# Post-norm decoder, 12 stages on one core: unwaiting launch, three ring banks, and two moved steps in the last cross attention

## The chip, the cores and the metric

The kernel runs on one core of one Trainium2 chip. The metric is the device time of one execution in microseconds (us). The profile is one execution, recorded by the hardware profiler. Its engines are TensorE (PE, with its weight loads as PEld), VectorE (DVE), ScalarE (ACT), GpSimd (POOL) and SyncE (SP), which issues all the transfers. Each engine works through its own list of instructions in order; between engines there are only semaphores.

## The reference, cut to what matters

x has 8 batches of 256 tokens of 256 features; the context has the same shape. Four layers of three sublayers each follow one another, all with the normalisation behind the sum:

```python
x = _layernorm(x + _L0_attn_ref(x, ...))          # l0a: 16 heads of 64, 4 key heads, tanh cap, causal
x = _layernorm(x + _L0_xattn_ref(x, ctx, ...))    # l0x
x = _layernorm(x + _L0_ffn_ref(x, ...))           # l0f
x = _layernorm(x + _L1_attn_ref(x, ...))          # l1a: 16 heads of 64, keys and values by way of rank 128
...                                               # l1x, l1f, l2a, l2x, l2f, l3a
x = _layernorm(x + _L3_xattn_ref(x, ctx, ...))    # l3x: 16 heads of 16, softmax over the HEADS (axis=1)
x = _layernorm(x + _L3_ffn_ref(x, ...))           # l3f
```

In l3x the softmax runs over the 16 heads at each pair of query and key:

```python
energy = jnp.einsum('bhqd,bhkd->bhqk', Q, K) / scale
energy = jnp.where(mask == 0, NEG_INF, energy)
attention = jax.nn.softmax(energy, axis=1)
x = jnp.einsum('bhqk,bhkd->bhqd', attention, V)
```

## The kernel before

The residual x stays in SBUF for the whole kernel (`core.x`, 16 tiles of 128 tokens), and so do the context (`core.ctx_t`), the identity for transposes and the table of the causal mask. Each of the twelve stages is one block with one list of instructions per engine, and a barrier of the engines stands between two blocks. SP loads the weights of the next stage into one of two arenas at the head of each stage (`prefetch`).

`load_stage` is the launch, a block of its own ahead of l0a. SP issues x, identity, causal table, context and then the four weights of l0a (wq and wo 1,024 KB each, wk and wv 256 KB each; x and context 2,048 KB each, causal table 256 KB, identity 64 KB), and waits until the first four have landed. The block of l0a opens behind the barrier, and its TensorE and VectorE begin with a wait for all four weights.

`attention64_stage` is l0a and l1a. It works on 8 batches, each in 8 periods, one per pair of heads: in period t TensorE computes the scores of pair t (`scores`), the product of probabilities and values of pair t - 3 (`values`), the transposes of the probabilities of pair t - 2 (`turn`), and then the tasks that are due in this period (`run_task`): turning x, projecting the next batch (q, k, v; `lat` is the rank-128 latent of l1a), and the output projection y of the batch before. Periods come from a table in `Attn64`: in l1a, k0, k1, q1 stand in period 2, k2, v0, q2 in period 5, k3, v1, v2 in period 6. The tasks share a ring of two PSUM banks, in the order of the table. A task waits for the one that had its bank last (`free`), whose result ScalarE, for y VectorE, has taken. ScalarE in a period: cap of the scores (l0a only), copy of the output of pair t - 3 (`take_out`), copy of half of the turned probabilities of pair t - 2 (`take_turned`), exponentials of pair t (`exps`), and last the copies of the period's tasks (`take`). The output has two banks, `ps_o`, by turns; the product of pair g waits for the turned probabilities of g and for the output copy of g - 2.

`l3_cross_stage` is l3x, in turns of four quarters each: turn m has the first scores of batch m, the final scores and exponentials of batch m - 1, the probabilities and values of batch m - 2, the output projection and residual sum of batch m - 3, and the preparation of batch m + 1. The x of batch m + 1 is turned into the one bank `ring` (`turn_x`), ScalarE copies it out (`take_x`), and behind that the bank goes to the value projection (`project_v`), then to the output projection (`output`). ScalarE in quarter 0, in this order: exponentials of the quarter, then the reciprocal of the sum over heads as the exponential of the negative logarithm (each with a table load of its own), then `take_x`. VectorE: `reduce_group` (maximum over heads, sums), `normalise` (needs that reciprocal), and `add`, the residual sum, at the end of quarter 1. The first lines of TensorE in a quarter of l3x:

```python
less_top(m, par, t)
if t == 0 and of_batch(m, -1):
    ring_free(m, "xt")
    pe.wait_ge(x_brought, m + 1)
    turn_x(xb)
if t == 1 and of_batch(m, 3):
    output(m)
```

`values` and then, in quarter 0, `project_v` end the quarter.

## Time and profile before

| | |
|---|---|
| time, median of 3 | 3430.99 us (3428.94 to 3438.53) |
| profiled execution, its own time | 3438.46 us |
| span of the profiled execution | 3436.7 us |
| mean granted clock of TensorE | 0.884 |
| TensorE busy, of the span | 2788.8 us, 81% |
| VectorE busy | 1815.3 us, 53% |
| ScalarE busy | 1329.4 us, 39% |
| GpSimd busy | 297.9 us, 9% |

The stages follow one another, so a share over the whole span says little about one of them; the views below are cut by stage (l0a from 15.4 to 346 us, l1a from 943 to 1328, l3x from 2977 to 3336). A granted clock of 1.00 is the full clock of TensorE, 0.50 the lower of its two levels. Ends of matmuls are modelled, since matmuls are pipelined.

### The profile page before, as it was taken

How to read it: one execution, taken by the hardware profiler on the slowest of the kernel's cores; microseconds unless marked ns; L12 is line 12 of the kernel's file. 1: busy time of each engine (PE TensorE's matmuls, PEld its weight loads, DVE VectorE, ACT ScalarE, POOL GpSimd, SP SyncE). 2: the span in 40 equal slices, each digit the busy share in tenths (PEclk: the TensorE clock that was granted, in tenths of full speed). 3: DMA queues.
4: the chain of work that ended last, by engine and by line, in shares of the span. 5: the costliest groups of instructions: out<-in, count | busy, mean ns of one | idle time of the engine just before them, and what ended most of it. 6: DMA issues, size and time to landing. Idle time of an engine off the chain costs nothing. (4 is left out here: it accounts for less than half of the span.)

```text
span 3436.7 us, 60320 instructions
## 1 busy us (share of the span) xinstructions
PE 2788.8 (81%) x21084; PEld 2000.1 (58%) x21176; DVE 1815.3 (53%) x5841; ACT 1329.4 (39%) x3034; POOL 297.9 (9%) x328
## 2 busy tenths in 40 slices
PE   6999898696689998984877878982899789788865
PEld 4776565596566665652555655651677566545532
DVE  2556455302345555557886774555223356567764
ACT  4776443121256654542112534540222133344432
POOL 0000210000000001000001001113000120111010
PEclk9999999555799999996888989995999999889985
DMA  2000200122200000001001000000000000000000
GB/s 96 1 0 1 70 19 0 74 98 98 89 18 1 0 0 28 1 0 39 0 0 43 1 1 9 0 13 21 28 27 26 1 14 0 7 10 7 6 1 25
DMA packets 25963, 75.00 MB, mean 22 GB/s; under 512 B 11067, under 2 KB 12354, under 8 KB 21062
## 3 DMA queue, kind: packets, MB, share of 16 engines
q1 hardware_dynamic: 25798, 72.89, 5.9%
q8 instruction: 93, 1.52, 0.2%
q14 instruction: 72, 0.59, 0.1%
HBM read 70.78 MB, written 2.10 MB: 21 GB/s over the span
## 5 line engine op out<-in xcount | busy, mean ns | idle before, releaser
L2550 DVE SCALAR_TENSOR_TENSOR x_res<-l2f_ps_y,l2f_by_e,x_res 128x256 f32<-128x256 f32 x128 | 56.0, 479 | 235.4 <-PE l2f_ps_y L2406 235.4
L1293 DVE CUSTOM_DVE_ANT_0 l1a_s_sb<-l1a_ps_s,causal 128x128 f32<-128x128 f32 (+1 forms) x256 | 76.0, 353 | 134.9 <-PE l1a_ps_s L1147 134.8
L819 DVE CUSTOM_DVE_ANT_0 l0x_masked<-l0x_pair,l0x_table 128x256 f32<-128x256 f32 x256 | 90.8, 420 | 61.5 <-PE l0x_pair L539 60.9
L819 DVE CUSTOM_DVE_ANT_0 l1x_masked<-l1x_pair,l1x_table 128x256 f32<-128x256 f32 x256 | 90.7, 420 | 59.3 <-PE l1x_pair L539 58.9
L1283 DVE TENSOR_TENSOR l0a_s_sb<-l0a_s_sb,causal 128x512 f32<-128x512 f32 x64 | 44.8, 699 | 136.9 <-ACT l0a_s_sb L1224 136.9
L1238 ACT ACTIVATE l1a_p_sb<-l1a_s_sb,l1a_row_min 128x128 f32<-128x128 f32 (+1 forms) x256 | 112.5, 443 | 0.2
L2920 ACT ACTIVATE l3x_e<-l3x_pair 128x1024 f32<-128x1024 f32 x64 | 62.5, 1021 | 118.9 <-PE l3x_pair L2821 118.9
L2406 PE MATMUL l2f_ps_y<-l2f_out_part,l2f_put 128*128 128x256 bf16 x768 | 89.7, 280 | 7.2 <-POOLq L2332 4.9
L823 DVE TENSOR_REDUCE l2x_peak<-l2x_pair 128x4 f32<-128x1024 f32 x64 | 75.4, 1221 | 37.4 <-PE l2x_pair L539 36.1
L2371 PE MATMUL l2f_ps_x<-l2f_pick,l2f_x_part 128*128 128x256 bf16 x768 | 88.1, 278 | 8.0 <-DVEq L2543 8.0
L2791 PE MATMUL l3x_pair<-l3x_qz,l3x_kz 32*128 32x256 f32 x1024 | 81.1, 427 | 15.8 <-DVE arena L2958 7.1
L2958 DVE TENSOR_TENSOR arena<-l3x_pair,arena 128x1024 f32<-128x1024 f32 x56 | 68.6, 1225 | 45.4 <-PE l3x_pair L2791 32.1
L1236 ACT ACTIVATE l0a_p_sb<-l0a_s_sb 128x128 f32<-128x128 f32 (+1 forms) x256 | 89.0, 352 | 3.3 <-DVE l0a_s_sb L1283 2.4
L819 DVE CUSTOM_DVE_ANT_0 l3a_masked<-l3a_pair,l3a_table 128x128 f32<-128x128 f32 (+1 forms) x256 | 73.7, 353 | 30.6 <-PE l3a_pair L539 30.2
L2371 PEld LDWEIGHTS l2f_ps_x<-l2f_pick,l2f_x_part 128*128 128x128 bf16 x768 | 76.0, 100 | 20.5 <-issue 10.6
L2406 PEld LDWEIGHTS l2f_ps_y<-l2f_out_part,l2f_put 128*128 128x128 bf16 x768 | 75.7, 100 | 20.8 <-POOLq L2332 5.3
L758 ACT ACTIVATE l0x_pt<-l0x_pair 128x1024 f32<-128x1024 f32 x64 | 62.0, 1021 | 60.8 <-PE l0x_pair L592 60.8
L758 ACT ACTIVATE l1x_pt<-l1x_pair 128x1024 f32<-128x1024 f32 x64 | 62.0, 1021 | 55.2 <-PE l1x_pair L592 54.2
L1115 PE MATMUL l0a_ring<-l0a_xt,arena 128*128 128x256 f32 x320 | 79.5, 395 | 4.1 <-ACT l0a_xt L1205 4.1
L2111 PE MATMUL l1f_ps_y<-l1f_wt_dn,l1f_ht 128*128 128x256 f32 x192 | 66.0, 501 | 17.0 <-ACT l1f_ht L2143 17.0
L3011 DVE TENSOR_TENSOR l3x_e<-l3x_e,l3x_share 128x1024 f32<-128x1024 f32 x64 | 78.4, 1266 | 2.6
L1625 PE MATMUL l0f_bank<-l0f_slots,l0f_w 128*128 x384 | 76.0, 378 | 3.5 <-ACT l0f_slots L1794 1.6
(746 smaller groups left out, 7037.1 us busy)
## 6 DMA issues: line engine op xcount, KB each, us to landing
l0f_w<-in_l0f_w_first SPq DMA_DIRECT2D x16, 1024.0 KB, 6.6
l0f_w<-in_l0f_w_second SPq DMA_DIRECT2D x8, 1024.0 KB, 5.9
l2f_wd<-in_l2f_wd SPq DMA_DIRECT2D x8, 768.0 KB
arena<-in_l0f_w_slot SPq DMA_DIRECT2D x2, 2048.0 KB, 7.8
arena<-in_l2f_wu SPq DMA_DIRECT2D x4, 682.0 KB
arena<-in_l2a_rpb SPq DMA_DIRECT2D x1, 2144.0 KB
l2a_rpb_t<-in_l2a_rpb_t SPq DMA_DIRECT2D x1, 2144.0 KB, 9.2
x_res<-in_x_tiles SPq DMA_DIRECT2D x1, 2048.0 KB, 7.5
```

Of the source, the lines that this page charges most:

```text
L758: act.activation(pt[tt % 2][:, 2 * half:2 * half + 2, :], src[:, :, 0:a.t_width], ACT.Exp).then_inc(exp_done, 1)
L819: last = dve.tensor_tensor_reduce(masked[:, 2 * half + j, cols], src[:, j, cols], tab, 1.0, -3e38, ALU.add, ALU.max, peak[t % 2][:, i, at: ...
L823: last = dve.tensor_reduce(at, src[:, :, :].rearrange("p j (i s) -> p j i s", i=QT), AX.X, ALU.max)
L1115: mm = pe.matmul(out[:, j, :], weight[:, f, (c + j) * P:(c + j + 1) * P], xt[:, f, :], start=f == 0, stop=f == FC - 1)
L1236: last = act.activation(to, src, ACT.Exp, scale=a.softcap, accum_out=total)
L1238: last = act.activation(to, src, ACT.Exp, scale=-1.0, bias=row_min[:, t % RING, j, i:i + 1], accum_out=total)
L1293: last = dve.tensor_tensor_reduce(s_sb[t % 2][:, j, cols], ps_s[j][:, cols], core.causal[:, i, 0:KEYS[i]], 1.0, 3e38, ALU.add, ALU.min, ro ...
L1625: mm = pe.matmul(ps_h[c % 2][:, 0:w], w1[j][:, f, c * P:(c + 1) * P], src(f, e), start=f == 0, stop=f == FC - 1)
L2371: mm = pe.matmul(ps_x[:, f, :], x_part[:, i, t, f * P:(f + 1) * P], pick[j][:, t, :], start=t == 0 and i == 0, stop=t == NT - 1 and i == 2)
L2406: mm = pe.matmul(ps_y[k % 2][:, i, :], put[j][:, 2 * k + i, s, :], out_part[:, n, s, :], start=s == 0 and n == 0, stop=s == ST - 1 and n == 2)
L2791: mm = pe.matmul(out[:, k * S:(k + 1) * S], kz[par][rows, c, k * P:(k + 1) * P], qz[par][rows, c, h, :], start=k == 0 or kind == "s", stop ...
L3011: dve.tensor_tensor(p, p, share[at][:, :].unsqueeze(1).to_broadcast([P, 2, WIDE]), ALU.mult).then_inc(prob_done, 1)
```

## The change

In the launch the first two tiles of x and the identity come first, then the weights, then the rest, with three semaphores instead of one and no wait of SP. l0a's TensorE waits for the first part ahead of its transposes and for the weights ahead of the second task; VectorE and GpSimd wait for the rest; SP waits for the context at the end of its list. Both 64-wide attentions get three ring banks, and the output goes down to one, so that it is still eight banks. In l3x `take_x` moves ahead of the logarithm, and `add` to the head of quarter 2.

```diff
--- before.py
+++ after.py
@@ -110,16 +110,17 @@
 def load_stage(core, first):
 
     nc = core.nc
-    loaded = core.ctx.enter_context(nc.semaphore("load_done"))
+    loaded = {n: core.ctx.enter_context(nc.semaphore(f"{n}_loaded")) for n in ("first", "rest", "ctx_t")}
+    core.loaded = loaded
     with nc.Block() as block:
         @block.sync
         def _(sp):
-            sp.dma_start(core.x[:, :, :], core.dram["x_tiles"]).then_inc(loaded, 16)
-            sp.dma_start(core.ident[:, :], core.dram["ident"]).then_inc(loaded, 16)
-            sp.dma_start(core.causal[:, :, :], core.dram["causal"]).then_inc(loaded, 16)
-            sp.dma_start(core.ctx_t[:, :, :], core.dram["ctx_t"]).then_inc(loaded, 16)
+            sp.dma_start(core.x[:, 0:QT, :], core.dram["x_tiles"][:, 0:QT, :]).then_inc(loaded["first"], 16)
+            sp.dma_start(core.ident[:, :], core.dram["ident"]).then_inc(loaded["first"], 16)
             prefetch(core, sp, first, 0)
-            sp.wait_ge(loaded, 64)
+            sp.dma_start(core.causal[:, :, :], core.dram["causal"]).then_inc(loaded["rest"], 16)
+            sp.dma_start(core.x[:, QT:NT, :], core.dram["x_tiles"][:, QT:NT, :]).then_inc(loaded["rest"], 16)
+            sp.dma_start(core.ctx_t[:, :, :], core.dram["ctx_t"]).then_inc(loaded["ctx_t"], 16)
 
         @block.gpsimd
         def _(pool):
@@ -973,7 +974,7 @@
     NK = a.kv_heads // 2
     WIDTH = P + S
     KEYS, S_AT = (P, S), (0, P)
-    LAG_T, LAG_PV = 2, 3
+    LAG_T, LAG_PV, RINGS = 2, 3, 3
     tasks, BOTH = a.tasks, ("act", "dve")
     with ExitStack() as ctx:
         st = Stage(core, name, ctx)
@@ -993,10 +994,10 @@
         ot = [sb(f"ot{i}", [P, PAIRS, S]) for i in range(2)]
         stats, mv, rstd = sb("stats", [P, NT, 6]), sb("mv", [P, NT, 2]), sb("rstd", [P, NT])
 
-        ring = [ps(f"ring{i}", [P, 2, S]) for i in range(2)]
+        ring = [ps(f"ring{i}", [P, 2, S]) for i in range(RINGS)]
         ps_s = [ps(f"ps_s{j}", [P, 2 * S]) for j in range(2)]
         ps_t = [ps(f"ps_t{j}", [P, 2 * S]) for j in range(2)]
-        ps_o = [ps(f"ps_o{i}", [P, 2, S]) for i in range(2)]
+        ps_o = ps("ps_o", [P, 2, S])
 
         brought, ring_done = sem("brought"), sem("ring_done")
         taken = {e: sem(f"{e}_taken") for e in ("act", "dve")}
@@ -1005,7 +1006,7 @@
         stats_ready, rstd_ready, min_begun = sem("stats_ready"), sem("rstd_ready"), sem("min_begun")
 
         def bank(n):
-            return ring[tasks.names.index(n) % 2]
+            return ring[tasks.names.index(n) % RINGS]
 
         def batches(eng, batch):
 
@@ -1051,6 +1052,7 @@
             if after:
                 prefetch(core, sp, after, len(core.stages))
             clear_previous(core, sp)
+            sp.wait_ge(core.loaded["ctx_t"], 16)
 
         @block.gpsimd
         def _(pool):
@@ -1061,6 +1063,7 @@
                 pool.tensor_copy(xb[:, :, :], core.x[:, bass.ds(b * QT, QT), :])
                 pool.drain().then_inc(brought, 1)
 
+            pool.wait_ge(core.loaded["rest"], 32)
             for b in range(1, 4):
                 bring(b, b == 1)
             with pool.Fori(4, B) as b:
@@ -1074,12 +1077,12 @@
 
                 if isinstance(b, int) and b < 0:
                     at = tasks.names.index(n)
-                    same = [m for m in tasks.names[:at] if m[0] != "y" and (tasks.names.index(m) - at) % 2 == 0]
+                    same = [m for m in tasks.names[:at] if m[0] != "y" and (tasks.names.index(m) - at) % RINGS == 0]
                     if same:
                         pe.wait_ge(taken["act"], tasks.after_task(b, same[-1], ("act",)))
                     return
                 at = tasks.names.index(n)
-                same = [m for i, m in enumerate(tasks.names[:at]) if (i - at) % 2 == 0 and (before if m[0] == "y" else after)]
+                same = [m for i, m in enumerate(tasks.names[:at]) if (i - at) % RINGS == 0 and (before if m[0] == "y" else after)]
                 if same:
                     eng = "dve" if same[-1][0] == "y" else "act"
                     pe.wait_ge(taken[eng], tasks.after_task(b, same[-1], (eng,)))
@@ -1157,12 +1160,12 @@
                     pe.wait_ge(taken["act"], tasks.before(b, ("act",)))
                 pe.wait_ge(pt_act, g + 1)
                 pe.wait_ge(pt_dve, g + 1)
-                wait_past(pe, o_taken, g - 1)
+                wait_past(pe, o_taken, g)
                 for j in range(2):
                     head = 2 * (n // REP) + j
                     for k in range(QT):
                         low, at = (0, 0) if k == 0 else (P, S)
-                        mm = pe.matmul(ps_o[n % 2][j * D:(j + 1) * D, 0, low:S], v[pp][:, k, head, :],
+                        mm = pe.matmul(ps_o[j * D:(j + 1) * D, 0, low:S], v[pp][:, k, head, :],
                                        pt[n % 2][:, j, at:at + S - low], start=k == 0, stop=k == QT - 1)
                 mm.then_inc(pv_done, 1)
 
@@ -1190,8 +1193,10 @@
                     for n in due(b, t, before, after):
                         run_task(b, par, n, before, after)
 
-            pe.wait_ge(w_loaded, w_n)
+            pe.wait_ge(core.loaded["first"], 32)
             for n in due(-1, 0, False, True):
+                if n == tasks.names[1]:
+                    pe.wait_ge(w_loaded, w_n)
                 run_task(-1, 1, n, False, True)
             batches(pe, batch)
 
@@ -1253,7 +1258,7 @@
                     return
                 g, n, pp = found
                 act.wait_ge(pv_done, g + 1)
-                act.activation(ot[pp][:, n, :], ps_o[n % 2][:, 0, :], ACT.Copy).then_inc(o_taken, 1)
+                act.activation(ot[pp][:, n, :], ps_o[:, 0, :], ACT.Copy).then_inc(o_taken, 1)
 
             def batch(b, par, before, after):
                 for t in range(PAIRS):
@@ -1338,7 +1343,7 @@
                     for n in due(b, t, before, False):
                         add(b, int(n[1]))
 
-            dve.wait_ge(w_loaded, w_n)
+            dve.wait_ge(core.loaded["rest"], 32)
             batches(dve, batch)
             aggregate(dve, stats, mv, stats_ready, range(NT - QT, NT))
             normalise_tiles(dve, core, mv, rstd, rstd_ready, 2, range(NT - QT, NT))
@@ -2934,14 +2939,14 @@
                     if t == 1 and of_batch(m, 1):
                         take_v(m, par)
                     exps(m, par, t)
+                    if t == 0 and of_batch(m, -1):
+                        take_x(m + 1)
                     if t == 0 and of_batch(m, 2):
                         act.wait_ge(total_ready, m - 1)
                         act.activation(total[:, :], total[:, :], ACT.Ln)
                         act.drain()
                         act.activation(total[:, :], total[:, :], ACT.Exp, scale=-1.0)
                         act.drain().then_inc(share_ready, 1)
-                    if t == 0 and of_batch(m, -1):
-                        take_x(m + 1)
                     if t >= 2 and of_batch(m, -1):
                         take_kq(m + 1, 1 - par, t - 2, ring)
 
@@ -3021,12 +3026,12 @@
 
             def turn(m, par):
                 for t in range(GROUPS):
+                    if t == 2 and of_batch(m, 3):
+                        add(m)
                     reduce_group(m, par, t)
                     normalise(m, par, t)
                     if known(m) and m == B + 2 and t == 0:
                         normalise_tiles(dve, core, mv, rstd, rstd_ready, 1, range(NT - 6))
-                    if t == 1 and of_batch(m, 3):
-                        add(m)
                     if known(m) and m == B + 1 and t == 2:
                         aggregate(dve, stats, mv, stats_ready, range(NT - QT))
```

## Rows read from the trace of the kernel before

**Rows 1.** Busy us (x instructions) by engine, granted clock, DMA, stages l0a, l1a, l3x.

```profile
15.40:346.00 330.60, 308.17 (x2082) 230.62 (x2083) 169.60 (x513) 222.83 (x825) 8.27 (x12) 0.99 0.02 9
...
943.00:1328.00 385.00, 348.70 (x2240) 258.25 (x2240) 199.79 (x961) 224.18 (x753) 8.01 (x11) 0.99 0.02 5
...
2977.00:3336.40 359.40, 293.16 (x2178) 175.84 (x2208) 256.03 (x275) 142.22 (x200) 41.42 (x40) 0.89 0.03 7
```

**Rows 2.** DMA issues: times issued, KB, us from issue to landing.

```profile
x_res<-in_x_tiles SPq DMA_DIRECT2D x1, 2048.0 KB, 7.5
```

**Rows 3.** The same stretches view of the launch; last column GB/s.

```profile
0.00:9.00 9.00, 0.00 (x0) 0.00 (x0) 0.00 (x0) 0.00 (x0) 0.79 (x7) 1.00 0.80 297
...
15.40:21.30 5.90, 0.00 (x0) 0.00 (x0) 0.00 (x0) 1.25 (x1) 0.59 (x1) 1.00 1.02 402
```

**Rows 4.** Launch in order: start us, us, what, idle before and its releaser.

```profile
4.39 0.45 SPq L62 DMA_DIRECT2D arena<-in_l0a_wo  x1
...
21.32 1.12 PE L1105 MATMUL l0a_ring<-ident,x_res 128*128 128x128 f32 x4 [21.32 <-DMA arena<-in_l0a_wo]
...
23.12 6.03 PE L1115 MATMUL l0a_ring<-l0a_xt,arena 128*128 128x256 f32 x16 [0.69 <-ACT l0a_xt L1205]
...
35.93 0.69 DVE L1283 TENSOR_TENSOR l0a_s_sb<-l0a_s_sb,causal 128x512 f32<-128x512 f32 x1 [35.93 <-ACT l0a_s_sb L1224]
```

**Rows 5.** Groups by line, l0a: busy us, mean ns, idle before.

```profile
L1115 PE MATMUL l0a_ring<-l0a_xt,arena 128*128 128x256 f32 x264 | 62.4, 379 | 0.0
```

**Rows 6.** Waits in l1a: us in total, times, longest.

```profile
PEld l1a_ring L1115 <- ACT l1a_kt L1213: 21.0, 14, 1.7
...
PE l1a_ring L1115 <- ACT l1a_kt L1213: 15.4, 14, 1.3
PEld l1a_ring L1125 <- ACT l1a_kt L1213: 12.3, 8, 2.0
...
PE l1a_ring L1125 <- ACT l1a_kt L1213: 9.1, 8, 1.6
```

**Rows 7.** TensorE in one batch of l1a, in order of time.

```profile
1084.24 1.99 PE L1115 MATMUL l1a_ring<-l1a_xt,arena 128*128 128x256 f32 x8 [1.08 <-ACT l1a_kt L1213]
```

**Rows 8.** Output copy, turned copy, next product in l0a.

```profile
140.80 0.39 ACT L1256 ACTIVATE l0a_ot<-l0a_ps_o 128x256 f32<-128x256 f32 x1
...
141.59 0.49 ACT L1248 ACTIVATE l0a_pt<-l0a_ps_t 128x384 f32<-128x384 f32 x1 [0.40 <-PE l0a_ps_t L1179]
...
144.07 0.64 PEld L1165 LDWEIGHTS l0a_ps_o<-l0a_pt,l0a_v 128*64 128x64 f32 x8 [0.33 <-issue]
```

**Rows 9.** Waits in l3x, 3000 to 3310 us.

```profile
PE l3x_ring L2772 <- ACT l3x_xt L2882: 6.9, 4, 4.3
```

**Rows 10.** Turn 4 of l3x in order of time; totals of turns 5 to 7.

```profile
3117.59 0.69 DVE L2985 TENSOR_TENSOR l3x_total<-arena 128x512 f32<-128x512 f32 x1
...
3118.70 1.28 ACT L2939 ACT_TABLE_LOAD   x1
...
3122.78 0.60 ACT L2882 ACTIVATE l3x_xt<-l3x_ring 128x512 f32<-128x512 f32 x1 [0.17 <-issue]
...
3123.43 1.81 PE L2772 MATMUL l3x_ring<-arena,l3x_ctv 128*128 128x256 f32 x4 [0.90 <-ACT l3x_xt L2882]
...
3125.11 0.68 DVE L3007 SCALAR_TENSOR_TENSOR l3x_share<-l3x_unif,l3x_total 128x512 f32<-128x512 f32 x1
...
3160.53 0.69 DVE L2985 TENSOR_TENSOR l3x_total<-arena 128x512 f32<-128x512 f32 x1
...
3199.38 0.69 DVE L2985 TENSOR_TENSOR l3x_total<-arena 128x512 f32<-128x512 f32 x1
...
3241.86 0.69 DVE L2985 TENSOR_TENSOR l3x_total<-arena 128x512 f32<-128x512 f32 x1
```

**Rows 11.** Stretches around the projection of turns 4 and 5; clock before DMA.

```profile
3120.00:3135.00 15.00, 12.34 (x54) 7.11 (x56) 7.91 (x7) 6.01 (x10) 2.22 (x2) 0.66 0.07 19
3162.00:3177.00 15.00, 12.27 (x72) 7.44 (x77) 9.09 (x9) 7.39 (x11) 3.52 (x2) 0.89 0.06 17
```

## What is predicted, and why

> **What bounds the kernel now.** I read the busy time of each stage first, because the twelve stages run one after the other and the change touches four places in three of them [rows 1]. In the first stage (l0a) TensorE is busy for 308.2 of 330.6 us, in the fourth (l1a) for 348.7 of 385.0, in the eleventh (l3x) for 293.2 of 359.4 with VectorE at 256.0: l0a and l1a are TensorE's, l3x is shared, with a granted clock of 0.89 where the other two have 0.99. Ahead of l0a lie 21 us in which no matmul runs. The second view is the launch: its transfers [rows 2, 3] and its order in time [rows 4]. The reader is to see that the first transpose stands at 21.32 us and was released by wo, the last weight, although x had landed 7.5 us after its issue; and that the last issue ends at 4.84. The third is what the ring matmuls wait for in l0a and l1a [rows 5, 6, 7], the fourth the output bank [rows 8], the fifth l3x: the one wait that the copy of x causes [rows 9], a turn in order of time [rows 10], and the clock around it [rows 11].
>
> **The change, part by part.**
>
> *Launch.* The order in the queue becomes 256 KB of x, 64 KB of identity, the four weights (2,560 KB), the mask table, the rest of x, the context. SP's wait for everything goes, so the barrier that ends the launch follows the ninth issue: today eight issues end at 4.84, a ninth is one more of the kind that takes 0.45 [rows 4], so about 5.3 us, and with the barrier l0a's block opens at about 6 (my estimate). TensorE then needs only the first two transfers, which at these rates are there before it; its transposes (1.12) and ScalarE's copy end by about 8. From k0 on it needs the weights: 2,880 KB, or 2.95 MB, are ahead. In the present launch 297 GB/s over the first 9 us are 2.67 MB [rows 3]; the missing 0.28 MB at the 402 GB/s of the last stretch of the launch [rows 3] take 0.7 us more. That is 9.7, and up to 1.5 us for the last piece of sixteen engines to land: I take 10.6 (10.0 to 11.2). k0 starts at 23.12 today [rows 4], so **12.5 us** (11.9 to 13.1). Behind it everything shifts together: VectorE's first use of the mask table moves from 35.93 to about 23.4, and mask plus rest of x (5.05 MB in the queue's order, about 15 us) are there by then; so is xb for batch 1, copied after that transfer and wanted later still. SP's new wait for the context at the end of its list has nothing behind it.
>
> *Third ring bank in l0a.* The projections of l0a have no idle time in front of them at all: 264 matmuls, 0.0 us [rows 5]. The bank is worth nothing there.
>
> *Third ring bank in l1a.* Three times a batch three projections come in one period, and the third goes into the bank of the first, which ScalarE can empty only after the period's exponentials. q2 at 1084.24 is an example [rows 7]. The waits of the view are 14 and 8: 24.5 us on the matmul row and 33.3 us on the weight load row [rows 6]. With three banks the third projection takes the bank of a task of the period before, emptied several us earlier (for q2 it is that of y1, for q1 that of q0, for v2 that of q2). A freed event is worth between 24.5 / 22 = 1.11 and 33.3 / 22 = 1.51 us; 1.31 in the middle, because the matmul behind a stall also starts with an empty pipeline. TensorE sets the pace of this stage, and ScalarE (224.2 of 385.0) has room for the shorter period: 22 x 1.31 = **28.9 us** (24.5 to 33.3).
>
> *One output bank instead of two, in both.* The product of pair g now waits for the copy of pair g - 1 rather than g - 2. Behind that wait on TensorE stand the transposes and all projections, so it would be dear. But ScalarE is in order: it copies the output of pair g - 1 and then, in the same period, the turned probabilities of pair g, and the product of g waited for those already. In the example the copy begins at 140.80, the turned copy at 141.59, the next product at 144.07 [rows 8]: the new condition was met 2.9 us earlier. Cost nothing; if that order did not hold, see the rivals.
>
> *Residual sum in l3x.* It moves from the end of quarter 1, behind the normalisation, to the head of quarter 2, ahead of the reduction. Nothing stands between these two places in VectorE's list. The instruction stream is the same, so this edit does nothing: no gain and no loss.
>
> *Copy of turned x in l3x.* Five turns (2 to 6) have both the logarithm and the copy. Today ScalarE ends the exponentials of quarter 0, loads a table (3118.70), takes the logarithm, loads another, takes the exponential, and only then copies x (3122.78); the value projection, whose bank this copy frees, starts at 3123.43 after a wait of 0.90 [rows 10]. Such waits sum to 6.9 us in four turns, the longest of 4.3, in turn 2 [rows 9]. The transposes are long done when the exponentials end, so the copy moves to about 3118.7 and the wait goes. Against it stands 0.60 of copy ahead of the logarithm: the share is ready at about 3123.3 instead of 3122.7 and VectorE comes for it at 3125.11 [rows 10], so it is covered; without that cover it is 0.6 a turn, 3.0 in all. ScalarE's next work follows both in either order.
>
> The projection lies on the loop that paces a turn, since VectorE's residual sum waits for the output projection behind it. And something larger hangs on it. From one total to the next, turn 4 takes 42.94, turn 5 38.85, turn 6 42.48 [rows 10], and over 15 us around the projection turn 4 has a clock of 0.66, turn 5 of 0.89 [rows 11]: in turn 4, where TensorE also waited for the copy, the low one of its two levels (1.2 and 2.4 GHz) lasts longer, and the turn is some 4 us longer. Without the wait I let turns 4 and 6 become like turn 5: 4.09 + 3.63 = 7.7, stall included. Turn 2 gives its 4.3. Turns 3 and 5 have next to no wait and give nothing. **12.0 us.** Lower end: the 6.9 of stalls go, but the low stretches stay, and turns 3 and 5 get the long one as well (2 x 4.1): -1. Upper end: no low stretch is left in any turn. What one costs is (1 - clock) x 15, so 5.1 for turn 4 and, by it, for 2 and 6, and 1.65 for turn 5 and, by it, for 3: 6.9 + 3 x 5.1 + 2 x 1.65 = 25.
>
> The sum is 12.5 + 28.9 + 12.0 = 53.4 us. Against the profiled execution (3438.46, of which 3436.7 is span) that is 3385.1. This execution is nearly the slowest of the times shown (3428.94 to 3438.53, median 3430.99), so a median should lie some 6 lower: **3379 us**.
>
> **The rivals.**
>
> *A. The low clock leaves l3x altogether,* because the wait for the copy is what lets it fall in every turn: with that wait gone, all five stretches go. Turn 4 against turn 5 speaks for it; that turn 5 falls too, with next to no such wait, speaks against it. Time: 25 instead of 12 in l3x, 3366. (The Trainium skill, page "TensorE: Matmul & The Clock Gate", section "Why this matters for your kernels", asks for no idle gaps between bursts of matmuls, since idleness brings the low level back. By that rule this rival would be the forecast; turn 5 agrees with it only as far as the wait for the probabilities, which stays, is such a gap too.)
>
> *B. l3x gives nothing.* The wait for the probabilities ahead of the projection is untouched, and the low stretches come and go with the phase. Time: 3379 + 12 = 3391.
>
> *C. The launch's barrier waits for the transfers anyway,* if the end of a block holds until what SP issued has landed. The trace does not show it, because SP waits by hand. Then the first transpose stays at about 21 and 12.5 us are lost: 3391.5.
>
> *D. The third bank uncovers the next wait:* the third projection of a period starts earlier, but ScalarE's three copies then run into its next period, and TensorE waits there. ScalarE's 224.2 of 385.0 speak against it. Half of the 28.9 lost gives 3393.
>
> *E. Slower: the single output bank.* If the copy of pair g - 1 ended behind the point where the product of g may start, each of 2 x 64 products would wait for the copy (0.39) and a handover like the 0.33 ahead of it today [rows 8]: 128 x 0.72 = 92 us, 3471. It decides from the point at which the copy ends later than the product's start; today 2.9 us are between them.
>
> **How the numbers follow.** The forecast has 0.66, A 0.12, B 0.10, C 0.05, D 0.04, E 0.03. What a measurement tells from no change is about 0.3%, 10 us. A to D are all faster by more; so faster has 0.96, slower 0.03 (E), same 0.01 (C and D and B together). The range takes the terms at their bounds: 13.1 + 33.3 + 25 = 71 off the median gives 3360, 11.9 + 24.5 - 1 = 35 off the profiled time gives 3403; cut to 8 in 10: 3363 to 3400, which holds A to D.
>
> **What the changed profile would show.** First transpose at about 6, k0 at 10 to 11. No wait of l1a's ring matmuls on the copy of k in the periods with three projections, and l1a some 29 us shorter; l0a's length from k0 on the same. In l3x the copy of x straight behind the exponentials, no wait of the value projection for it, turns 4 and 6 under 40 us, VectorE's order unchanged. I am wrong if the first transpose stays behind wo, if the products wait for the output copy, or if l3x keeps its length.

## The result, and the profile after

The changed kernel takes 3377.68 us (median of 4 runs, 3376.63 to 3381.59) against 3430.6 for the kernel before: a ratio of 0.9843, with a 95% interval of 0.9826 to 0.9860. Measured again beside other versions it took 3374.41 (0.9843, 0.9828 to 0.9858). The forecast was 3379, and 3385.1 for the profiled execution, which took 3381.59 (span 3379.9). The sum holds; two of its three terms do not.

The length of a stage is taken here from the end of one stage's normalisation to the end of the next, read to 0.1 us. Between the two profiled executions l0a with its launch is 9.1 us shorter (forecast 12.5), l1a 28.4 (28.9) and l3x 20.1 (12.0). The other nine stages together are 0.8 longer.

First the stretches view of the same three stages after the change, in the columns of [rows 1]: length, busy time of PE, PEld, DVE, ACT and POOL, granted clock, DMA.

```profile
6.30:336.70 330.40, 308.72 (x2081) 230.68 (x2082) 169.35 (x512) 222.65 (x825) 8.11 (x12) 0.99 0.05 21
934.00:1290.60 356.60, 343.27 (x2240) 260.14 (x2240) 199.65 (x960) 223.14 (x753) 7.98 (x11) 0.99 0.02 5
2942.50:3281.80 339.30, 285.71 (x2208) 169.41 (x2208) 257.06 (x274) 141.61 (x200) 43.31 (x40) 0.92 0.03 8
```

In l1a TensorE does the same 2,240 matmuls with 23.0 us less in which none runs (36.3 before, 13.3 now) and 5.4 us less busy time. In l3x busy time falls too, by 7.5 us, although the matmuls are the same (the trace before lacks 30 of their records): the granted clock rose from 0.89 to 0.92.

The launch in order of time, to be held against [rows 4]: start, duration, what, and in brackets the idle time ahead of it and its releaser.

```profile
3.65 1.26 SPq L121 DMA_DIRECT2D causal<-in_causal  x1
...
5.45 0.49 SPq L123 DMA_DIRECT2D ctx_t<-in_ctx_t  x1
...
6.38 1.09 PE L1108 MATMUL l0a_ring<-ident,x_res 128*128 128x128 f32 x4 [6.38 <-PEq L115]
...
12.57 6.72 PE L1118 MATMUL l0a_ring<-l0a_xt,arena 128*128 128x256 f32 x16 [5.11 <-DMA arena<-in_l0a_wo]
...
23.52 1.99 PE L1118 MATMUL l0a_ring<-l0a_xt,arena 128*128 128x256 f32 x8 [0.69 <-ACT l0a_v L1221]
...
27.02 0.69 DVE L1288 TENSOR_TENSOR l0a_s_sb<-l0a_s_sb,causal 128x512 f32<-128x512 f32 x1 [27.02 <-ACT l0a_s_sb L1229]
```

The transposes start at 6.38, as forecast, but k0 at 12.57 and not at 10.6, and VectorE's first mask comes 8.9 us earlier than before (27.02 against 35.93), although k0 comes 10.55 earlier. Of the 1.64 us between the two, 0.69 is a longer run of the sixteen projections of k0 and q0 (6.72 against 6.03 in [rows 4]). The other 0.95 is something new: q1, at 23.52, waits for ScalarE's copy of v0.

What the ring's projections of l1a still wait for on the copy of k, out of the waits view (total us, times, longest); [rows 6] had 14 and 8 such waits:

```profile
PEld l1a_ring L1118 <- ACT l1a_kt L1218: 1.1, 1, 1.1
...
PE l1a_ring L1118 <- ACT l1a_kt L1218: 0.7, 1, 0.7
```

The single output bank, in a period of l0a like that of [rows 8]: the copy at 135.96, the turned copy at 136.75, and the next product at 139.23, released by nothing but its own issue.

```profile
135.96 0.38 ACT L1261 ACTIVATE l0a_ot<-l0a_ps_o 128x256 f32<-128x256 f32 x1
136.75 0.49 ACT L1253 ACTIVATE l0a_pt<-l0a_ps_t 128x384 f32<-128x384 f32 x1 [0.40 <-PE l0a_ps_t L1182]
...
139.23 0.64 PEld L1168 LDWEIGHTS l0a_ps_o<-l0a_pt,l0a_v 128*64 128x64 f32 x8 [0.33 <-issue]
```

Turns 4 and 5 of l3x in order of time (the answer to [rows 10]), from the total that opens each. The copy of x, L2887, now follows the exponentials directly, ahead of the table load of the logarithm.

```profile
3070.77 0.69 DVE L2990 TENSOR_TENSOR l3x_total<-arena 128x512 f32<-128x512 f32 x1
3071.76 0.60 ACT L2887 ACTIVATE l3x_xt<-l3x_ring 128x512 f32<-128x512 f32 x1
3072.38 1.28 ACT L2946 ACT_TABLE_LOAD   x1
...
3074.61 1.09 PE L2848 MATMUL l3x_ps_o<-l3x_e,l3x_v 128*32 128x256 f32 x16 [2.32 <-DVE l3x_e L3016]
3075.64 1.13 PE L2777 MATMUL l3x_ring<-arena,l3x_ctv 128*128 128x256 f32 x4
...
3107.90 0.69 DVE L2990 TENSOR_TENSOR l3x_total<-arena 128x512 f32<-128x512 f32 x1
...
3108.81 0.60 ACT L2887 ACTIVATE l3x_xt<-l3x_ring 128x512 f32<-128x512 f32 x1
...
3111.74 1.96 PE L2848 MATMUL l3x_ps_o<-l3x_e,l3x_v 128*32 128x256 f32 x16 [2.39 <-DVE l3x_e L3016]
...
3151.11 0.69 DVE L2990 TENSOR_TENSOR l3x_total<-arena 128x512 f32<-128x512 f32 x1
```

And the clock around the projection of the same two turns, as in [rows 11]:

```profile
3073.00:3088.00 15.00, 13.39 (x100) 8.19 (x100) 10.93 (x12) 6.68 (x10) 3.38 (x2) 1.00 0.08 19
3110.00:3125.00 15.00, 13.26 (x52) 6.96 (x53) 8.22 (x8) 5.82 (x9) 2.53 (x2) 0.54 0.06 17
```

In both turns the projection follows the product without a wait, and in both TensorE waited 2.3 to 2.4 us for the probabilities just before. In turn 4 the clock stays at 1.00; in turn 5 it falls to the lower level at once (the product takes 1.96 in place of 1.09), and that turn takes 43.21 us (3107.90 to 3151.11) against 37.13 for turn 4. In the kernel before each of turns 2 to 6 had a low stretch, some of them short: the clocks over whole turns are 0.87, 0.96, 0.88, 0.96 and 0.88. Now turn 5 alone has one, and a long one (0.84; the other four turns are at 1.00). Of the wait for the copy little is left; this row, of the weight loads, had 10.3 us before, and the matmul row 6.9 [rows 9]:

```profile
PEld l3x_ring L2777 <- ACT l3x_xt L2887: 0.9, 2, 0.5
```

### The profile page after: what moved, and what is told of

It reads as the page before. It is cut to its first block and busy times, and to the rows that moved or that the text cites. A ratio compares the mean times of both kernels' runs of the same rounds, so it can differ in the third digit from the quotient of the medians.

```text
span 3379.9 us, 60387 instructions
## 1 busy us (share of the span) xinstructions
PE 2786.5 (82%) x21176; PEld 1994.9 (59%) x21176; DVE 1816.4 (54%) x5841; ACT 1327.1 (39%) x3034; POOL 300.0 (9%) x328
## 5 line engine op out<-in xcount | busy, mean ns | idle before, releaser
L824 DVE TENSOR_REDUCE l2x_peak<-l2x_pair 128x4 f32<-128x1024 f32 x64 | 75.4, 1220 | 37.5 <-PE l2x_pair L540 36.1
L2376 PEld LDWEIGHTS l2f_ps_x<-l2f_pick,l2f_x_part 128*128 128x128 bf16 x768 | 75.5, 99 | 20.2 <-issue 10.6
L2963 DVE TENSOR_TENSOR arena<-l3x_pair,arena 128x1024 f32<-128x1024 f32 x56 | 68.6, 1224 | 34.6 <-PE l3x_pair L2796 20.6
## 6 DMA issues: line engine op xcount, KB each, us to landing
ctx_t<-in_ctx_t SPq DMA_DIRECT2D x1, 2048.0 KB, 16.9
```

What stands on the lines that cost most here:

```text
L824: last = dve.tensor_reduce(at, src[:, :, :].rearrange("p j (i s) -> p j i s", i=QT), AX.X, ALU.max)
L2376: mm = pe.matmul(ps_x[:, f, :], x_part[:, i, t, f * P:(f + 1) * P], pick[j][:, t, :], start=t == 0 and i == 0, stop=t == NT - 1 and i == 2)
```

## The experiments

Two tables collect what the profiled executions show. First, how much shorter (-) or longer each of three stages is than in the kernel before, us. Stages that a version does not touch differ by up to 4.5 us from one execution to the next, l3x by about 3, so less than that is no finding in a stage; in l0a what is smaller is read from the launch itself.

| version | l0a with launch | l1a | l3x | time, median | ratio to before (95%) |
|---|---|---|---|---|---|
| changed kernel | -9.1 | -28.4 | -20.1 | 3377.68 | 0.9843 (0.9826 to 0.9860) |
| the same again (g1) | -8.1 | -28.0 | -19.8 | 3374.41 | 0.9843 (0.9828 to 0.9858) |
| launch alone (e1) | -10.2 | +0.2 | -2.9 | 3418.85 | 0.9963 (0.9951 to 0.9976) |
| banks alone (e2) | +1.7 | -28.1 | +1.0 | 3401.83 | 0.9909 (0.9893 to 0.9924) |
| copy of x alone (e3) | +0.1 | +0.8 | -20.1 | 3409.71 | 0.9932 (0.9917 to 0.9947) |
| all but the copy of x (e4) | -9.6 | -27.6 | -3.0 | 3393.93 | 0.9886 (0.9866 to 0.9905) |
| l0a at two and two banks (f1) | -10.9 | -28.1 | -20.1 | 3368.34 | 0.9814 (0.9794 to 0.9834) |
| wk, wq first (f2) | -12.6 | -28.0 | -17.6 | 3369.44 | 0.9814 (0.9794 to 0.9835) |
| projection first (f3) | -8.3 | -27.9 | -37.0 | 3355.22 | 0.9780 (0.9759 to 0.9800) |
| output copy last (f4) | +17.9 | +15.8 | -19.8 | 3444.56 | one run |
| later transfers held (g3) | -10.4 | -28.4 | -20.0 | 3377.80 | 0.9854 (0.9834 to 0.9873) |
| f1, f2 and f3 together (g2) | -13.8 | -27.6 | -37.0 | 3347.95 | 0.9772 (0.9756 to 0.9788) |
| g2, issues behind the barrier (g4) | -14.8 | -28.5 | -33.6 | 3348.34 | 0.9764 (0.9750 to 0.9778) |

Second, turns 2 to 6 of l3x, us, each from one total to the next:

| version | 2 | 3 | 4 | 5 | 6 | sum |
|---|---|---|---|---|---|---|
| before | 40.1 | 38.7 | 42.9 | 38.9 | 42.5 | 203.1 |
| launch alone (e1) | 41.1 | 42.3 | 43.4 | 38.9 | 37.6 | 203.4 |
| all but the copy of x (e4) | 41.1 | 42.3 | 43.4 | 38.9 | 37.6 | 203.4 |
| copy of x alone (e3) | 31.6 | 37.1 | 37.1 | 43.2 | 36.0 | 185.0 |
| changed kernel | 31.6 | 37.1 | 37.1 | 43.2 | 36.0 | 185.0 |
| the same again (g1) | 31.6 | 38.7 | 37.1 | 43.3 | 36.1 | 186.7 |
| projection first (f3) | 31.6 | 34.9 | 35.0 | 34.9 | 34.6 | 170.9 |

**e1, the launch alone:** load_stage and the four waits of SP, POOL, PE and DVE in l0a as in the change, nothing else.

```diff
-            sp.wait_ge(loaded, 64)
...
+            sp.dma_start(core.ctx_t[:, :, :], core.dram["ctx_t"]).then_inc(loaded["ctx_t"], 16)
...
+            pe.wait_ge(core.loaded["first"], 32)
...
```

> Only the launch is changed; the ring, the output banks and the last cross attention stay as before. By the prediction: 12.5 us shorter, first copy of scores' mask at about 23.4. By the profile after: the first projection stands only 10.55 us earlier (12.57 against 23.12) and two projections run 0.7 longer, so 9.9 us shorter, as no third bank makes q1 wait here. A rival, that the 8.9 measured at VectorE's first mask is all that the launch can give and the ring has no part in it: 8.9 or less.

```profile
12.28 5.43 PE L1118 MATMUL l0a_ring<-l0a_xt,arena 128*128 128x256 f32 x16 [5.02 <-DMA arena<-in_l0a_wo]
21.09 1.89 PE L1118 MATMUL l0a_ring<-l0a_xt,arena 128*128 128x256 f32 x8
24.49 0.69 DVE L1288 TENSOR_TENSOR l0a_s_sb<-l0a_s_sb,causal 128x512 f32<-128x512 f32 x1 [24.49 <-ACT l0a_s_sb L1229]
```

l0a ends 10.2 us earlier (9.9 expected by the profile after), and VectorE's first mask comes 11.4 us earlier than before, so the rival of 8.9 or less falls. k0 starts at 12.28, within the scatter of the runs with this launch (11.63 to 13.46 in seven of them); with two ring banks q1, at 21.09, waits for nothing.

**e2, ring and output banks alone.**

```diff
-    LAG_T, LAG_PV = 2, 3
+    LAG_T, LAG_PV, RINGS = 2, 3, 3
...
-        ps_o = [ps(f"ps_o{i}", [P, 2, S]) for i in range(2)]
+        ps_o = ps("ps_o", [P, 2, S])
...
```

> Only the ring (three banks) and the output (one bank) of the two 64-wide attentions are changed. By the prediction: l1a 28.9 us shorter, l0a unchanged, sum 28.9. By the profile after: l1a 28.4 shorter, l0a 0.7 to 0.9 longer, since q1 of the first batch now shares its bank with v0 right ahead of it, sum 27.6. Rival D (ScalarE's copies as the next wait): 14 to 15. Rival E (output bank exposed): 60 us and more slower.

l1a is 28.1 us shorter (28.4 expected). l0a is longer by 1.7, within what this stage scatters, but q1's wait of 0.69 is now there with the old launch too. Rivals D and E fall.

**e3, the copy of x alone, and e4, all but the copy of x.**

```diff
                     exps(m, par, t)
+                    if t == 0 and of_batch(m, -1):
+                        take_x(m + 1)
...
-                    if t == 0 and of_batch(m, -1):
-                        take_x(m + 1)
```

> Only the copy of turned x stands ahead of the logarithm. By the prediction: 12.0 us shorter, one short low stretch of the clock left in turns 3 to 6. If the wait for the copy is what brings the low stretches and the 2.4 us wait for the probabilities alone mostly does not: about 20 us shorter, with no more than one of the five turns 2 to 6 over 40 us. Rival A: 25, no low stretch at all. Rival B (the low stretches go by the phase of the run, not by the wait): 7 or less, and long turns as many as before (three).

> The changed kernel with the copy of turned x put back behind the exponential of the reciprocal; launch, rings and the moved residual sum stay. If the copy gives the gain in l3x: about 20 us slower than the changed kernel, near 3398, with three or more turns over 40 us again. If the 60 us by which the stage starts earlier changed the clock by themselves: near 3378. By the prediction's 12.0: 3390.

With the copy alone l3x is 20.1 us shorter, and turn for turn within 0.1 us the stage of the changed kernel, although it begins 28 us later in the execution: one long turn, the fifth. Without the copy's move and with everything else, l3x keeps its sum of turns (203.4 against 203.1), is 17.1 us longer than in the changed kernel (about 20 expected), and the wait is back:

```profile
PE l3x_ring L2777 <- ACT l3x_xt L2887: 7.0, 4, 4.3
```

So the copy decides how long the turns are in total, and the place of the stage in the execution doesn't (rival B falls). Which turns are long does change from one execution to another: turns 2, 4 and 6 are over 40 us in the kernel before, turns 2, 3 and 4 in e1 and e4, and turn 3 takes 38.7 us in g1, which is the changed kernel once more, against 37.1 in its first profile. e1 and e4 settle the residual sum as well: e4 has it moved and e1 has not, and their turns agree to 0.01 us. Whole times say the same less sharply: the copy is worth 0.7% by e3, 0.4% by e4 against the changed kernel, and e4's runs spread over 17 us.

**f1, l0a back at two ring banks and two output banks.**

```diff
-    LAG_T, LAG_PV, RINGS = 2, 3, 3
+    LAG_T, LAG_PV, RINGS = 2, 3, 3 if a.low_rank else 2
...
+        OUTS = 4 - RINGS
+        ps_o = [ps(f"ps_o{i}", [P, 2, S]) for i in range(OUTS)]
...
```

> The changed kernel with l0a back at two ring banks and two output banks; l1a keeps three and one. If the wait of q1 for the copy of v0 at 23.52 (0.69, 1.09 on the weight load row) is what the third bank costs l0a: that wait is gone, l0a 0.7 to 1.7 us shorter, all else equal, near 3376.5. If the missing part of the launch's gain lies elsewhere: l0a unchanged. If the single output bank cost l0a anything: more than 2 us shorter.

```profile
11.63 5.43 PE L1119 MATMUL l0a_ring<-l0a_xt,arena 128*128 128x256 f32 x16 [4.49 <-DMA arena<-in_l0a_wo]
...
20.45 1.89 PE L1119 MATMUL l0a_ring<-l0a_xt,arena 128*128 128x256 f32 x8
...
23.84 0.69 DVE L1289 TENSOR_TENSOR l0a_s_sb<-l0a_s_sb,causal 128x512 f32<-128x512 f32 x1 [23.84 <-ACT l0a_s_sb L1230]
```

q1's wait is gone. From k0's start to VectorE's first mask, less the duration of k0 and q0, it is 23.84 - 11.63 - 5.43 = 6.78 us; in e1 also 6.78; in the changed kernel 27.02 - 12.57 - 6.72 = 7.73. Up to there the third bank costs l0a 0.95 us. In the length of the stage it can't be seen: from the first mask to the end of l0a the kernel before took 309.3 us, the changed kernel 309.2 and, in g1, 310.3, f1 and e1 310.6. The medians of f1 and f2 lie 8 to 9 us below the changed kernel's, more than their edits explain; the profiled execution of each is the slowest of its five, and the changed kernel was not run beside them, so this stays open.

**f2, wk and wq first, each with a semaphore of its own.**

```diff
-            prefetch(core, sp, first, 0)
+            prefetch(core, sp, first, 0, {n: loaded[n] for n in ("wk", "wq")})
...
-                if n == tasks.names[1]:
+                if not a.low_rank and n in ("k0", "q0"):
+                    pe.wait_ge(core.loaded["w" + n[0]], 16)
+                elif n == tasks.names[1]:
...
```

> The changed kernel with wk and wq first of l0a's weights, each with a semaphore of its own: k0 waits for wk alone, q0 for wq alone, the batches for the rest. If k0's start at 12.57 is set by the landing of the last weight wo: k0 starts at about 7.6 to 8.5 (x, identity and wk are 576 KB), q0 at 11 or so, VectorE's first mask at 22.4 to 23, total 4 to 4.6 us shorter, near 3373.5. If the pieces of all transfers land interleaved, so that wk lands little ahead of wo: k0 at 11 to 12, less than 1.5 us shorter. If the mask table then becomes the next wait: VectorE's first use at 17.5 or later with a DMA as its releaser.

```profile
4.29 1.55 SPq L127 DMA_DIRECT2D x_res<-in_x_tiles  x1
...
7.07 1.09 PE L1113 MATMUL l0a_ring<-ident,x_res 128*128 128x128 f32 x4 [7.07 <-PEq L120]
...
9.07 5.59 PE L1123 MATMUL l0a_ring<-l0a_xt,arena 128*128 128x256 f32 x16 [0.90 <-ACT l0a_xt L1218]
```

k0 starts at 9.07 (7.6 to 8.5 expected), behind the copy of turned x and not behind a weight any more. In this execution one issue of SP took 1.55 us, and the barrier opened at 7.07, where it opened at 6.38 in the changed kernel. l0a is 3.5 us shorter than in the changed kernel (4 to 4.6 expected).

**f3, the value projection of l3x ahead of the product of quarter 0.**

```diff
+                    if t == 0 and of_batch(m, 1):
+                        project_v(m)
                     values(m, par, t)
-                    if t == 0 and of_batch(m, 1):
-                        project_v(m)
```

> The changed kernel with TensorE's value projection of l3x ahead of the product of probabilities and values in quarter 0, so that it fills the wait for the probabilities (2.38 and 2.39 us in turns 3 and 5) that the changed kernel still has. If idle time of TensorE ahead of the projection is what brings the low clock: the long stretch of turn 5 (0.50 to 0.62 over 3110 to 3125) is gone, that turn falls from 43.2 to about 37, and with up to 1.9 us of filled wait in each of seven turns l3x is 6 to 19 us shorter, 3359 to 3372. If the phase decides: some turn keeps a long low stretch and the gain is at most the filled waits, 0 to 13. Slower side: VectorE paces the turns and the product, now 1.3 us later, holds back the sums: 5 to 9 us longer.

Turn 5 in order of time, and the clock over 15 us from its projection on:

```profile
3092.25 1.13 PE L2777 MATMUL l3x_ring<-arena,l3x_ctv 128*128 128x256 f32 x4
...
3095.62 1.09 PE L2848 MATMUL l3x_ps_o<-l3x_e,l3x_v 128*32 128x256 f32 x16
```

```profile
3093.00:3108.00 15.00, 14.87 (x118) 8.50 (x117) 12.62 (x13) 6.41 (x10) 3.39 (x2) 1.00 0.06 17
```

The projection fills the wait, the clock stays at 1.00, and turn 5 takes 34.9 us, less than the 37 expected. All five turns are alike but the first. l3x is 37.0 us shorter than before, 16.9 more than in the changed kernel (6 to 19 expected). What the product of probabilities and values waits for the probabilities, over most of the stage, first in the changed kernel and then in f3:

```profile
PE l3x_ps_o L2848 <- DVE l3x_e L3016: 30.5, 16, 5.1
...
PE l3x_ps_o L2848 <- DVE l3x_e L3016: 20.2, 11, 5.1
```

**f4, the output copy last in ScalarE's period.**

```diff
-                    take_out(b, par, t)
                     take_turned(b, par, t)
...
                         take(b, par, n)
+                    take_out(b, par, t)
```

> The changed kernel with ScalarE's output copy of both 64-wide attentions at the end of its period, behind the copies of the tasks, so that the cover named for the single output bank (the copy of pair g - 1 ahead of the turned copy of pair g) is taken away. By rival E's price: each of 2 x 64 products waits 0.4 to 0.72 us, 50 to 92 us slower than the changed kernel, 3430 to 3470, with waits of the output matmuls on ScalarE's output copy. If the copy is off the path wherever it stands: no change.

```profile
PE l0a_ps_o L1168 <- ACT l0a_ot L1261: 20.9, 37, 1.6
...
PE l1a_ps_o L1168 <- ACT l1a_ot L1261: 36.4, 42, 2.7
```

The two rows are of the middle of each stage, without its ends. l0a is 27.0 and l1a 44.2 us longer than in the changed kernel, 71 together (50 to 92 expected), and the products now wait for the output copy. Rival E's price was real; what keeps the change from paying it is the place of the copy in ScalarE's list.

**g1, g2, g3 and g4.** Run side by side: the changed kernel again, f1 to f3 together, the changed kernel with its later transfers held back, and g2 with three issues moved behind the barrier. The edit of g3, at the head of SP's list in l0a and out of load_stage (g4 has the same without the wait); it also holds back the weights of l0x, which SP issues behind these three:

```diff
+            if not a.low_rank:
+                sp.wait_ge(w_loaded, w_n)
+                sp.dma_start(core.causal[:, :, :], core.dram["causal"]).then_inc(core.loaded["rest"], 16)
+                sp.dma_start(core.x[:, QT:NT, :], core.dram["x_tiles"][:, QT:NT, :]).then_inc(core.loaded["rest"], 16)
+                sp.dma_start(core.ctx_t[:, :, :], core.dram["ctx_t"]).then_inc(core.loaded["ctx_t"], 16)
```

> The changed kernel once more, beside the next three on one chip: 3377 to 3380, k0 between 11.6 and 13.1 as in the runs so far that share its launch.

> The changed kernel with the three edits that were tried singly: two ring and two output banks in l0a, wk and wq first with semaphores of their own, the value projection ahead of the product in l3x. If they are independent (1.8 and 3.5 us in l0a, 16.9 in l3x, by the stages of the profiled runs): 22 us shorter than the changed kernel, 3355 to 3357. If q1's wait is hidden once k0 starts earlier: 20.

> The changed kernel, but mask table, rest of x and context are issued by SP only when l0a's four weights have landed. If the later transfers share the bandwidth with the weights (about 1 MB of them had been moved when wo landed) and so cost the launch its missing 2 us: k0 starts at 9.7 to 11.2 in place of 11.6 to 13.1, l0a 1 to 2 us shorter, VectorE's first mask still without a transfer ahead of it. If wo's landing is set by its own pieces: k0 at 11.6 to 13.1 as before, no change. Slower side: if the rest of x, now landing at 19 to 21, is late for batch 1: l0a longer, with a wait on that transfer.

> The version with the three edits, and the issues of mask table, rest of x and context moved behind the barrier, to the head of SP's list in l0a, with no wait. If the barrier that follows SP's last issue (5.94 in the changed kernel) is what the first transpose waits for: first transpose at 4.0 to 4.8 in place of 6 to 7, k0 at 6 to 8.5 as far as wk has landed, 1 to 3 us shorter than the version with three edits. If wk's landing binds: less than 1 us.

g1 took 3374.41 with k0 at 13.46, a little outside what was expected of both. g2 and g4 are the fastest versions tried: g2 takes 3347.95, 26.5 us below g1 on the same chip, where 22 were expected; in the profiles l0a (5.7) and l3x (17.2) give 22.9 of it. In g3 the barrier opens earlier, since SP has three issues less in the launch: the first transpose starts at 4.29, and k0 at 11.24:

```profile
4.26 0.72 PEld L1110 LDWEIGHTS l0a_ring<-ident,x_res 128*128 128x128 f32 x4 [4.26 <-DMA ident<-in_ident]
...
11.24 6.75 PE L1120 MATMUL l0a_ring<-l0a_xt,arena 128*128 128x256 f32 x16 [5.86 <-DMA arena<-in_l0a_wo]
```

The stretches view of the launch, last column GB/s, first for the changed kernel and then for g3, shows what was moved until k0 could start:

```profile
0.00:9.00 9.00, 1.09 (x4) 0.72 (x4) 0.00 (x0) 1.88 (x2) 0.79 (x7) 1.00 0.75 275
9.00:12.50 3.50, 0.00 (x0) 0.00 (x0) 0.00 (x0) 0.00 (x0) 0.00 (x0) 1.00 1.03 430
```

```profile
0.00:9.00 9.00, 1.09 (x4) 0.72 (x4) 0.00 (x0) 1.88 (x2) 0.79 (x7) 1.00 0.76 280
9.00:11.20 2.20, 0.00 (x0) 0.00 (x0) 0.00 (x0) 0.00 (x0) 0.00 (x0) 1.00 0.46 194
...
9.00:10.00 1.00, 0.00 (x0) 0.00 (x0) 0.00 (x0) 0.00 (x0) 0.00 (x0) 1.00 0.91 385
10.00:11.20 1.20, 0.00 (x0) 0.00 (x0) 0.00 (x0) 0.00 (x0) 0.00 (x0) 1.00 0.09 34
```

When wo lands in the changed kernel, 275 x 9 + 430 x 3.5 = 3.98 MB have been moved, 1.03 MB more than x, identity and weights hold. In g3 it is 280 x 9 + 194 x 2.2 = 2.95 MB, which is what is ahead. k0 then starts 1.3 us earlier than in the changed kernel, and 0.4 to 2.2 earlier than in the seven runs with its launch. The last two rows show what is left: by 10.0 us 2.9 of the 2.95 MB had been moved, and then 1.2 us passed, at 34 GB/s, until wo counted as landed. (The Trainium skill, page "DMA: Bandwidth & Descriptors", section "Queues, rings and completion order", says that a transfer is split over up to 16 engines and that completion is not in the order of issue. The 1.03 MB show later transfers under way before wo had landed. That one of them also completed first, these rows do not show: the mask table landed 9.5 us after its issue at 3.65, behind wo.) In the time of the whole kernel g3's gain is not to be seen (0.9854 against 0.9843). In g4 the transposes start at 4.04 and k0 at 6.04, as expected, but q0 waits for wq until 10.54. l0a is 1.0 us shorter than in g2, and the kernel is not faster:

```profile
10.54 3.78 PE L1125 MATMUL l0a_ring<-l0a_xt,arena 128*128 128x256 f32 x8 [0.75 <-DMA arena<-in_l0a_wq]
```

## Why the prediction was right, and where it was not

*The total* was forecast at 53.4 us below the profiled execution; it came to 56.9. The launch gave 3.4 less than its term, l3x 8.1 more, l1a 0.5 less, stages that nothing touches the rest. The median's 3379 is so near because these errors have opposite signs, and that is luck.

*Launch: mis-sized, 12.5 forecast, 9.1 measured* (8.1 and 10.2 in g1 and e1, by where k0 fell). The order of events was right: the transposes start behind the barrier at 6.38, k0 waits for the last weight, the mask table is there in time, rival C does not hold. The step that failed is k0 at 10.6; it started at 12.57, 1.97 us later. The forecast took the bytes ahead in the queue as all that is moved until wo lands. The later transfers had a share too, which g3 puts at 1.3 us in this comparison of two single executions. The other 0.6 is in g3 as well: the bytes were nearly through at 10.0 and not at 9.7, and wo counted as landed 1.2 us later, where the forecast had allowed 0.9 for the last pieces without a row that shows it. "Behind it everything shifts together" failed too, by the 0.69 us that k0 and q0 took longer and the 0.95 of q1's wait, below. The three make 3.6 us, about the 3.4 that are missing.

*Third bank in l0a: "worth nothing" was right for the steady batches and wrong for the first.* There v0 and q1 are projected one right behind the other, since y0 and y1, which stand between them in the table, do not exist yet; their places in it, 3 and 6, are the same bank of three. It costs 0.95 us up to the first mask (f1). I had looked at the bank a task gains, not at the one that its neighbours in the first batch lose.

*Third bank in l1a: right.* 28.9 forecast, 28.4 measured, and 27.6 to 28.5 in all versions with it but f4. 21 of 22 waits are gone, at 1.35 us each; 1.31 was the middle of two prices. The parts show that such a stall costs more than the idle time in it: 23.0 us less idle time, near the matmul row's 24.5, and 5.4 us less busy time. (In l0a, too, q1's eight matmuls take 1.99 us behind their wait in the changed kernel and 1.89 without it in f1.)

*One output bank: right.* No product waits for the copy; f4 takes the cover away and pays 71 us, where rival E had 92 for 128 products; the rows of f4 show 37 + 42 of them waiting.

*Residual sum in l3x: right.* Moved or not, the turns agree to 0.01 us (e1 against e4).

*Copy of turned x: the mechanism was right, the term mis-sized, 12.0 forecast, 20.1 measured.* The stalls went, 6.9 us. The rest is clock, by an estimate from the granted clock: (1 - 0.89) x 359.4 = 39.5 us of lost clock before, (1 - 0.92) x 339.3 = 27.1 after, 12.4 less, and the two make 19.3 of the 20.1. The clocks are rounded, which is worth some 3 us here; the same sum over turns 2 to 6 alone, with their own clocks, gives 11.7 less, 18.6 with the stalls, and these turns are 18.1 us shorter. The step that failed is what becomes of the low stretches. I let turns 4 and 6 become like turn 5 with its shorter low stretch, and turn 2 give only its stall. In fact turns 2, 3, 4 and 6 lost their low stretch, giving 8.6, 1.7, 5.8 and 6.4, while turn 5 got a longer one and gave back 4.4.

*Rival A* held half: with TensorE's wait for the copy most low stretches went, but not all five, as the wait for the probabilities remained. Of three such waits nearly alike, 2.38 us in turn 3, 2.32 in turn 4 and 2.39 in turn 5, only the last brought the low level in the changed kernel's first profile; in g1, with the same three waits, turn 3 had a short low stretch as well (0.96 over the turn). f3 fills that wait too and the last long stretch goes; l3x then gives 37.0, more than A's 25, since 10.3 us of the wait itself go with it (30.5 in the changed kernel, 20.2 in f3). (By the Trainium skill, page "TensorE: Matmul & The Clock Gate", section "Why this matters for your kernels", one should leave no idle gaps beyond a certain length between bursts of matmuls. The prediction left that length out; the 2.39 us ahead of turn 5's fall do not reach it, and here the measurement decides: f3 fills the gap and the clock reads 1.00 against 0.54 in turn 5, while turn 4 of the changed kernel, at 1.00 behind its gap, shows that not every such gap costs.) Why the long fall comes in turn 5 and not in another, in e3, in g1 and in the changed kernel alike, is not settled.

## What to carry to other kernels

When a wait of TensorE goes, price it twice: the wait itself, and the stretch at the lower clock that follows it; here the second was the larger part (an estimated 12 against 6.9 us), and a piece of independent work put into the next gap (f3) was worth nearly as much again (16.9 after 20.1). A bank more in a ring changes who shares with whom: go through the first and last batches, where tasks are missing, as well as the steady ones. In a launch, what stands behind a weight in the queue can still slow it (here 1.03 MB moved before wo had landed), so let the first consumer wait for its own weight alone: with that k0 started at 9.07 in place of 12.57 (f2).

## What the runs showed of the hardware

Of SP's nine issues in the new launch one, not always the same, mostly took much longer than its neighbours' 0.4 to 0.6: causal 1.26 us in the changed kernel and 1.85 in g1, x 1.55 in f2, context 1.43 in g2. Nothing that the profile shows explains it, and the barrier behind the launch comes later by it: the first transpose stands at 6.38 in the changed kernel and at 7.13 in g1. The first sixteen projections of l0a took 5.22 us (e3) to 6.75 us (g3) in different executions, although the granted clock reads 1.00 from 12.5 to 17.5 us of the changed kernel, where they took 6.72; sixteen of the same kind take 3.72 at 27.77 us in g1. So at the very start the column does not tell at which level they ran.
